# Fold's bias rows: summed by VectorE and spread by products with ones, instead of summed by TensorE

### What does this kernel compute?

```python
def ffn(x):                                   # experts
    scores = einsum('bsd,ed->bse', x, w_gate_router)
    ...                                       # softmax of the top two: weights
    hidden = silu(gate) * up
    return einsum('bsef,edf,bse->bsd', hidden, w_down_proj, weights)

def attn(x):                                  # 16 heads of 128 form one score
    Q = x @ WQ.T + bQ                         # WQ: 2048 x 256
    K = tile(x @ WK.T + bK)                   # WK: 512 x 256, four times over
    V = tile(x @ WV.T + bV)
    scores = einsum('btd,bsd->bts', Q, K)     # causal mask, then softmax
    attn = softmax(scores) / sqrt(128)
    return (attn @ V) @ proj                  # proj: 2048 x 256

x = x + 0.5 * ffn(layernorm(x))
x = x + attn(layernorm(x))
x = x + 0.5 * ffn(layernorm(x))
```

### Which lines change?

The two bias rows are no longer sums of twelve TensorE products each. VectorE sums weight rows times the bias of each partition over the four head groups (add_rows), for the query row, the value row and the value row's router columns. ScalarE and VectorE split the 522 columns once, and TensorE adds over the partitions with a matrix of ones, two products for each row. The statistics of the attention's first four tiles move ahead of these sums in the last chunk, the normalisation behind the weighing of its third block. GpSimd splits proj as before, but wk, wq, wv and proj_r only once the normalisation is done.

```diff
--- before.py
+++ after.py
@@ -375,7 +375,7 @@
             raw_dn = fold.aw["raw_dn"]
             fold.parts_in((h_hi, h_lo), (xt_hi, xt_lo))
             raw_rt = sb("raw_rt", [P, KD, E])
-            fold.router_in(raw_rt, (xt_hi, xt_lo), sb)
+            fold.router_in(raw_rt, raw_gu, (xt_hi, xt_lo), sb)
             x_in = prep.x_in
             gate_in = [sem("gate0_in"), sem("gates_in")]
             up_in = [sem("up0_in"), sem("ups_in")]
@@ -485,9 +485,11 @@
                         nc.gpsimd.memset(as_f32(fold.ones), 1.0).then_inc(fold.ones_set, 1)
             prep.token_weights(pool, CHUNKS - 1, wb_made)
             if load is not None:
-                for n in ("proj", "bv", "bq", "wk", "wq", "wv", "proj_r"):
+                fold.part_low(pool, "proj")
+                after.rstd_of(pool, 0)
+                pool.wait_ge(after.xn_done, 1)
+                for n in ("wk", "wq", "wv", "proj_r"):
                     fold.part_low(pool, n)
-                after.rstd_of(pool, 0)
 
         @block.scalar
         def _(act):
@@ -532,9 +534,7 @@
                     fold.router_high(act)
                     for k in range(KD):
                         fold.proj_t_high(act, k, misc_ps)
-                    fold.part_high(act, "bv", [(att_in, 16 * 9)])
-                    fold.part_high(act, "bq", [(bq_folded, R - 1)])
-                    fold.part_high(act, "wk", [(wk_ready, 2), (dn_made, CT * (CHUNKS - 1))])
+                    fold.part_high(act, "wk", [(att_in, 16 * 9), (wk_ready, 2), (dn_made, CT * (CHUNKS - 1))])
                     fold.part_high(act, "wq", [(folded, R - 1)])
                 silu(c, 2)
                 if not last and prep.carried is None:
@@ -549,6 +549,8 @@
                     fold.part_high(act, "wv", [(att_in, 16 * 9), (fold.proj_r_made, 1)])
                     fold.part_high(act, "proj_r", [(fold.proj_r_done, 1)])
                 hi(c, par, 4)
+                if last and fold is not None:
+                    fold.rows_high(act)
                 silu(c, 5)
                 hi(c, par, 5)
 
@@ -656,10 +658,17 @@
                         prep.xt_low(dve, c + 1, 1 - par, k // (CT // KD), misc_ps)
                 if last and fold is not None:
                     fold.proj_t_low(dve, 1, misc_ps)
+                    for sem_, value in ((att_in, 16 * 9), (bq_folded, R - 1), (wk_ready, 2), (folded, 2 * (R - 1))):
+                        dve.wait_ge(sem_, value)
+                    after.statistics(dve, 0)
+                    fold.query_row(dve)
+                    fold.value_row(dve)
                 if not (isinstance(c, int) and c + 2 >= CHUNKS):
                     prep.statistics(dve, c + 2)
                 gate_up(c, 2)
                 weigh(c, 2)
+                if last and fold is not None:
+                    after.normalise(dve, 0)
                 gate_up(c, 3)
                 low(c, par, 2)
                 weigh(c, 3)
@@ -667,6 +676,7 @@
                     prep.top_two(dve, c + 1, misc_ps)
                 elif fold is not None:
                     fold.proj_routed(dve, misc_ps)
+                    fold.value_logits_row(dve)
                 gate_up(c, 4)
                 low(c, par, 3)
                 weigh(c, 4)
@@ -724,8 +734,7 @@
             chunk(CHUNKS - 1, 1, False, True)
             low(CHUNKS - 1, 1, FB - 1)
             if fold is not None:
-                after.statistics(dve, 0)
-                after.normalise(dve, 0)
+                fold.rows_low(dve)
                 fold.dve(dve, ident)
             else:
                 for k in range(CT - KD, CT):
@@ -896,21 +905,24 @@
         self.y_bias, self.v_bias = sb("y_bias", [P, KD]), sb("v_bias", [P, self.SHIFT + 1])
         self.made, self.high, self.pad = sem("fold_made"), sem("fold_high"), sem("fold_pad")
         self.parts = {n: (sb(f"{n}_hi", [P, NG, c], F32R), sb(f"{n}_lo", [P, NG, c], F32R))
-                      for n, c in (("proj", XW), ("bv", 1), ("bq", 1))}
+                      for n, c in (("proj", XW),)}
         hi, lo = self.parts["proj"]
         self.parts["proj"], self.parts["proj_r"] = (hi, lo), (hi[:, :, D:XW], lo[:, :, D:XW])
         self.proj_r = sb("proj_r", [P, NG, E])
-        names = ("wk", "wv", "wq", "proj", "bv", "bq", "proj_r")
+        names = ("wk", "wv", "wq", "proj", "proj_r")
         self.diag = sb("fold_diag", [P, D])
         self.row_made, self.row_read = sem("row_made"), sem("row_read")
         self.ones_set, self.router_summed = sem("router_ones_set"), sem("router_summed")
         self.centred, self.router_hi_done, self.router_lo_done = (sem(f"router_{n}") for n in ("centred", "hi_done", "lo_done"))
         self.proj_t_made, self.proj_t_hi_done, self.proj_t_lo_done = (sem(f"proj_t_{n}") for n in ("made", "hi_done", "lo_done"))
         self.proj_r_made, self.proj_r_done = sem("proj_r_made"), sem("proj_r_done")
+        self.rows_done, self.rows_hi_done, self.rows_lo_done = sem("rows_done"), sem("rows_hi_done"), sem("rows_lo_done")
         self.part_hi, self.part_lo = ({n: sem(f"{n}_{which}_done") for n in names} for which in ("hi", "lo"))
 
     def parts_in(self, h, xt):
 
+        c0 = NG * (self.KW + D)
+        self.rows_hi, self.rows_lo = (t[:, 0, :, :].rearrange("p f n -> p (f n)")[:, c0:c0 + self.KW + XW] for t in h)
         for n, c0, c in (("wk", 0, self.KW), ("wq", NG * self.KW, D)):
             self.parts[n] = tuple(t[:, 0, :, :].rearrange("p f n -> p (f n)")[:, c0:c0 + NG * c]
                                   .rearrange("p (g d) -> p g d", g=NG) for t in h)
@@ -918,10 +930,6 @@
 
     def raw(self, n):
 
-        if n == "bv":
-            return self.aw[n][:, :].rearrange("p (g o) -> p g o", o=1)
-        if n == "bq":
-            return self.aw[n][:, 0, :].rearrange("p (g o) -> p g o", o=1)
         if n == "proj_r":
             return self.proj_r[:, :, :]
         return self.aw[n][:, :, :]
@@ -930,8 +938,9 @@
         hi, lo = self.parts[n]
         return (hi[:, :, 0:D], lo[:, :, 0:D]) if n == "proj" else (hi[:, :, :], lo[:, :, :])
 
-    def router_in(self, raw_rt, xt, sb):
-
+    def router_in(self, raw_rt, raw_gu, xt, sb):
+
+        self.rows = raw_gu[:, :, :].rearrange("p k n -> p (k n)")[:, 0:self.KW + XW]
         self.proj_t_hi, self.proj_t_lo = (t[:, 0, :, :] for t in xt)
         ones = sb("ones", [P, P], F32R)
         self.ones = ones[:, :]
@@ -999,6 +1008,40 @@
         parts = bank[:, 0:NG * 2 * E].rearrange("p (g a e) -> p g e a", a=2, e=E)
         self.nc.vector.tensor_reduce(self.proj_r[:, :, :], parts, AX.X, ALU.add).then_inc(self.proj_r_done, 1)
 
+    def add_rows(self, dve, out, weights, scale):
+
+        for g in range(NG):
+            if g == 0:
+                ins = self.nc.vector.tensor_scalar(out, weights(g), scale(g), None, ALU.mult)
+            else:
+                dve.wait_ge(self.rows_done, self.rows_n)
+                ins = self.nc.vector.scalar_tensor_tensor(out, weights(g), scale(g), out, ALU.mult, ALU.add)
+            self.rows_n += 1
+            ins.then_inc(self.rows_done, 1)
+
+    def query_row(self, dve):
+
+        self.rows_n = 0
+        bq, wk = self.aw["bq"], self.aw["wk"]
+        self.add_rows(dve, self.rows[:, 0:self.KW], lambda g: wk[:, g, :], lambda g: bq[:, 0, g:g + 1])
+
+    def value_row(self, dve):
+        bv, proj = self.aw["bv"], self.aw["proj"]
+        self.add_rows(dve, self.rows[:, self.KW:self.KW + D], lambda g: proj[:, g, :], lambda g: bv[:, g:g + 1])
+
+    def value_logits_row(self, dve):
+        bv = self.aw["bv"]
+        dve.wait_ge(self.proj_r_done, 1)
+        self.add_rows(dve, self.rows[:, self.KW + D:], lambda g: self.proj_r[:, g, :], lambda g: bv[:, g:g + 1])
+
+    def rows_high(self, act):
+        act.wait_ge(self.rows_done, 3 * NG)
+        self.nc.scalar.activation(self.rows_hi, self.rows, ACT.Copy).then_inc(self.rows_hi_done, 1)
+
+    def rows_low(self, dve):
+        dve.wait_ge(self.rows_hi_done, 1)
+        self.nc.vector.tensor_tensor(self.rows_lo, self.rows, as_f32(self.rows_hi), ALU.subtract).then_inc(self.rows_lo_done, 1)
+
     def part_high(self, act, n, arrived):
         for summed_or_loaded in arrived:
             act.wait_ge(*summed_or_loaded)
@@ -1023,20 +1066,21 @@
 
         a_ps, b_ps, row_ps, vbias_ps = self.places()
         blocks = [slice(m * P, (m + 1) * P) for m in range(KD)]
-        for n in ("bq", "wk"):
-            pe.wait_ge(self.part_lo[n], 1)
-        group(row_ps, pairs("bq", "wk", lambda x, g: x[:, g, :].broadcast_to([P, P]))).then_inc(self.row_made, 1)
+        pe.wait_ge(self.rows_lo_done, 1)
+        rows = (self.rows_hi, self.rows_lo)
+        group(row_ps, [(self.ones, r[:, 0:self.KW]) for r in rows]).then_inc(self.row_made, 1)
         for gates_and_ups_read in used[0]:
             pe.wait_ge(*gates_and_ups_read)
-        pe.wait_ge(self.part_lo["wq"], 1)
+        for n in ("wk", "wq"):
+            pe.wait_ge(self.part_lo[n], 1)
         for m, d in enumerate(blocks):
```

(4 more changed lines are left out.)

### What did one profiled run look like?

How to read it: one execution, slowest core, us unless ns; L and a number is a source line. 1 busy time by engine, 2 the same in 40 slices (tenths; PEclk the granted TensorE clock), 3 DMA queues, 4 the chain that set the end, 5 groups by cost and what they waited for, 6 DMA issues and landing times.

```text
span 648.3 us, 11295 instructions
## 1 busy us (share of the span) xinstructions
PE 639.7 (99%) x4023; PEld 559.0 (86%) x4023; DVE 454.5 (70%) x1271; ACT 239.4 (37%) x515; POOL 132.8 (20%) x263
## 2 busy tenths in 40 slices
PE   8999999999999999999999999999999999999998
PEld 4787888879787899999999998888889889889888
DVE  5977676767747376876876866777776767767553
ACT  5423233332324343434444444343332332333321
POOL 1213040332102323432332322211010110100100
DMA  7480011000000000000000000000000000000001
GB/s 248 135 261 1 2 51 48 2 1 0 1 0 1 1 1 1 2 2 1 1 2 1 2 2 1 1 2 1 8 27 33 1 32 32 0 32 0 33 1 66
DMA packets 17020, 16.73 MB, mean 26 GB/s; under 512 B 1744, under 2 KB 16464, under 8 KB 16976
## 3 DMA queue, kind: packets, MB, share of 16 engines
q1 hardware_dynamic: 15600, 14.33, 6.7%
q10 hardware_dynamic: 1376, 1.84, 0.8%
HBM read 11.96 MB, written 4.19 MB: 25 GB/s over the span
## 4 chain that ended last, share of the span: by engine, by line
PE 90%; DVE 5%; ACT 1%; DMA 1%; issue 1%; ACTq 0%; DVEq 0%
PE s L320 38%; PE q L768 20%; PE q L1517 8%; PE s L1490 7%; PE s L1438 3%; PE q L1438 3%; PE q L1504 3%; PE q L291 2%; DMA moe_raw_gu<-in_w_up 1%; PE q L300 1%; PE q L333 1%; DVE moe_gu L608 1%; DVE moe_hid L614 1%; DVE moe_h_lo L619 1%; PE s L1016 1%
## 5 line engine op out<-in xcount | busy, mean ns | idle before, releaser
L320 PE MATMUL s<-xt_hi,gu_hi 128*128 128x512 f32 x384 | 123.5, 402 | 0.0
L517 ACT ACTIVATE moe_h_hi<-moe_hid 128x512 fp32r<-128x512 f32 x96 | 60.7, 632 | 167.1 <-DVE moe_hid L614 166.7
L320 PE MATMUL s<-xt_lo,gu_hi 128*128 128x512 f32 x384 | 120.9, 395 | 0.1
L320 PE MATMUL s<-xt_hi,gu_lo 128*128 128x512 f32 x384 | 120.6, 395 | 0.0
L608 DVE TENSOR_TENSOR moe_gu<-moe_sg,s 128x512 f32<-128x512 f32 x96 | 65.7, 685 | 72.2 <-PE s L320 40.0
L768 PE MATMUL q<-dn_hi,moe_h_hi 128*128 128x256 f32 x384 | 109.5, 285 | 1.5 <-DVE moe_h_lo L619 1.2
L768 PE MATMUL q<-dn_hi,moe_h_lo 128*128 128x256 f32 x384 | 106.9, 278 | 0.0
L768 PE MATMUL q<-dn_lo,moe_h_hi 128*128 128x256 f32 x384 | 106.9, 278 | 0.0
L320 PEld LDWEIGHTS s<-xt_lo,gu_hi 128*128 128x128 f32 x384 | 72.0, 187 | 17.7 <-DVE xt_lo L248 0.4
L320 PEld LDWEIGHTS s<-xt_hi,gu_lo 128*128 128x128 f32 x384 | 72.0, 187 | 17.5
L320 PEld LDWEIGHTS s<-xt_hi,gu_hi 128*128 128x128 f32 x384 | 68.7, 188 | 15.2 <-issue 0.5
(11 more groups left out here) (228 smaller groups left out, 1064.6 us busy)
## 6 DMA issues: line engine op xcount, KB each, us to landing
x<-in_x SPq DMA_DIRECT2D x7, 512.0 KB, 3.5
out<-x SPq DMA_DIRECT2D x7, 512.0 KB, 2.9
moe_raw_gu<-in_wq SPq DMA_DIRECT2D x3, 512.0 KB, 7.7
moe_raw_gu<-in_proj SPq DMA_DIRECT2D x3, 512.0 KB, 4.7
wq_proj<-in_w_down SPq DMA_DIRECT2D x1, 768.0 KB, 10.8
moe_raw_gu<-in_w_gate ACTq DMA_DIRECT2D x1, 640.0 KB, 7.1
moe_raw_gu<-in_w_up ACTq DMA_DIRECT2D x1, 640.0 KB, 8.9
wk<-in_wk SPq DMA_DIRECT2D x1, 512.0 KB, 4.0
```

Source lines behind the costliest of these rows:

```text
L320: last = self.nc.tensor.matmul(out, self.w[a][:, k, block_of], b[:, par, k, :], start=i == 0, stop=i == len(terms) - 1)
L517: nc.scalar.activation(h_hi[:, par, fb, :], hid[:, fb % 2, :], ACT.Copy).then_inc(hi_done, 1)
```

### How fast was the old version?

| what | value |
|---|---|
| median of three runs | 650.43 us |
| the profiled execution: time / span | 650.07 / 648.3 us |
| TensorE (PE) busy | 639.7 us, 99% of the span |
| VectorE (DVE) busy | 454.5 us, 70% |
| ScalarE (ACT) busy | 239.4 us, 37% |
| GpSimd (POOL) busy | 132.8 us, 20% |
| share of the chain of waits on PE / DVE | 90% / 5% |
| granted TensorE clock, mean | 1.0 of full speed |

### What did the forecast say?

The prediction took TensorE as the limit, running without a stop into the attention. Its costs, net of the products saved, summed as 2.3 + 2 + 4.5 = 8.8 us slower; it forecast 659.5 us, range 654.0 to 663.5.

### What happened to the run time?

New time over old: 1.0142, so slower.

The kernel as changed takes 659.95 us (median of four runs, 659.12 to 660.50) against 650.48 us before: a ratio of 1.0142, 95% interval 1.0129 to 1.0156, or 9.5 us more. The profiled execution took 659.12 us with a span of 657.3 us (650.07 and 648.3 us before). The mean granted clock of TensorE is 0.992 where it was 1.0.

The account below looks back on a forecast made before the run.

Parts of the forecast that it names:

- The saving: TensorE's bias rows: twelve products each (2.9 us for both) become four with ones (0.5 us), so 2.4 us leave TensorE.
- The place of the rows: Head of the fold: TensorE waits for rows_low behind the last block's low part; stop 4.7 us, 2.3 us slower on balance.
- VectorE's longer list: VectorE from 217.84 us: statistics, sums and normalisation ahead of the rows, partly in some 6 us idle; 2 us more.
- GpSimd's splits hold VectorE up: Three weight splits back to back from about 226.6 us hold VectorE's last low parts and logit sums some 4.5 us.
- The strongest way to the other side: Low parts and rows fit VectorE's idle time, ready before TensorE asks; 2.4 us gain remains: 648.0 us; chance of faster 0.03.
- what a stop does to TensorE: After the long stop ahead of the fold, a lower granted clock could add a microsecond; no row showed it.
- later products give nothing back: After the stop of about 11 us, later TensorE products, which were its limit, recover none of the lost time.
- the stop's three terms: TensorE's stop ahead of the fold: 4.7 us waiting for rows, 2 us longer VectorE list, 4.5 us GpSimd splits.

### Why was the prediction right, and which of its steps missed?

The forecast was a slowdown to 659.5 us, within 654.0 to 663.5; the kernel takes 659.95 us. The main cause of the measured outcome is that TensorE now stands still for 11.8 us ahead of the fold, waiting for the bias rows' low part, which VectorE makes last in its list. Against the 20 products saved (2.4 us) this decides the sign.

- **The saving.** Twelve products for each row become two: 2.4 us were predicted. Twenty products at the usual pace of 0.12 us are 2.4 us. Right.
- **The place of the rows.** The prediction said that the stop would be 4.7 us even if nothing else moved, as VectorE makes the rows' low part only after the last block's low part, and that this would be 2.3 us slower on balance. With the sums cut to one term and GpSimd's splits to one column for each head group, the stop was 4.8 us: right. The kernel took 653.56 us, 3.2 us more than before and not 2.3: the lower clock behind the stop, below, is not in that balance.
- **VectorE's longer list.** 2 us were predicted. With the splits short, cutting the sums took the stop from 6.6 to 4.8 us: 1.8 us. Right. (VectorE's idle time that the prediction put at some 6 us adds up to 6.9 us in the trace before.)
- **GpSimd's splits hold VectorE up.** 4.5 us were predicted; making the splits short took 5.2 us off the stop and 4.7 us off the time (659.95 to 655.27 us), with VectorE's own list untouched. Sums and splits overlap: with the sums cut first, the stop fell by 3.8 us to 8.0, and the splits were then worth 3.2 us. So 5.2 us is what the splits cost beside the full sums, not a share of their own. The splits began at 225.0 us and not at 226.6 us as predicted, and what they held was one low part and two of the four short sums, not the last low parts, which kept their usual time. A low-part subtraction with two operands in SBUF took 2.58 us beside a split and 0.69 us without; a sum over 8 columns 1.49 us against 0.23 us; a gate-up with one operand in PSUM took 0.68 us both beside a split and without. Of the same thing the Trainium skill says ("GPSIMD Engine Reference", in the table of its first section) that GpSimd shares its SBUF interfaces with VectorE and contends with VectorE's instructions that have two SBUF inputs or run in a two-port mode. The trace agrees for the two-input ones; the short sum that took 1.49 us has one tensor input, and whether it ran in such a mode no run here shows.
- **The strongest way to the other side** was that rows and low parts would fit into VectorE's idle time, for 648.0 us. VectorE's timeline as changed marks no idle time from 216.8 to 234.9 us, and even with sums and splits both cut short the rows came 4.8 us after TensorE asked.
- **The step that was mis-sized: what a stop does to TensorE.** The prediction left a lower clock out of its sum ("could add a microsecond"). The granted clock fell to 0.5 (1.2 GHz) within the stop and stayed there for 3.2 us after it; the first 15 products came every 0.21 us instead of 0.12. The fold, with 20 products fewer, took 7.9 us from its first product to the transposes where the pace of before gives 8.6 - 2.4 = 6.2 us: 1.6 us lost. The stop need not be long for it: behind the 4.8 us stop of the kernel with sums and splits cut short the clock was at 0.5 as well, and the fold took 8.5 us, over 2 us lost. That the idle time is the cause of the lower clock no run here isolates: 45 products put into the stop ended 1.95 us too early and the clock still fell later. The Trainium skill ("TensorE: Matmul & The Clock Gate", section "What's actually happening") has the clock at either 1.2 or 2.4 GHz according to how busy the array has lately been, and the trace agrees with these two levels.
- **The step that missed: "later products give nothing back".** They gave a little back. In the second experts phase five chunks took 129.9 us instead of 130.6 us; so they did, with 129.9 to 130.2 us, in the profiled executions of all six kernels that had a stop, and 130.7 us in that with the new order alone, which had none. Why the pace is better is not settled. The profiled execution as changed also was 1.0 us ahead before it came to any changed instruction, which differs from run to run (0.0 to 1.0 us in the profiled executions of seven changed kernels).

The sum of the traces is then 11.8 (stop) - 2.4 (products) + 1.6 (clock) = 11.0 us at the transposes, less 1.0 us of head start and 0.8 us of pace, which makes 9.2 us against 9.0 us between the two spans. So the predicted 659.5 us came out close because an omitted cost of 1.6 us and an omitted 0.8 us in return are small and opposite, and the stop's three terms, 11.2 us by the prediction's figures, measured 11.8. Part of this is luck. The prediction's terms add up to 8.8 us, which is 659.2 us; the other 0.3 us of the forecast stand in no term.

What of the change was harmless: the new order of statistics, normalisation and splits, put alone into the kernel before, takes 650.55 us (ratio 1.0001, 0.9992 to 1.0011). There the splits hold VectorE up by only 0.3 us, and TensorE does not wait for its list. In the changed kernel the longer list runs into the splits, and TensorE waits for its end. Whether the splits in their old place would have spared the changed kernel their cost was not run. And moving the rows behind A and B in TensorE's list, with all work kept, gives 655.31 us: half of the loss goes. TensorE then waits 5.6 us for the gate-up of the fifth of the six blocks, which the same late list holds up and whose PSUM bank A needs.

### What carries over to other kernels?

Before work is moved from the engine that sets the time to one that is 70% busy, look up where the bound engine will ask for the result and what stands ahead of it in the other engine's list: here a saving of 2.4 us bought a stop of 11.8 us, and 3.5 us of the stop's floor of 4.8 us could be read from two timestamps of the trace before (TensorE's asking at 229.45 us, the end of the last low part at 232.97 us). Check also which instructions of a third engine run beside the new work: VectorE's subtractions and sums in SBUF stood until GpSimd's 2.4 us instructions had ended, even where they had only 8 columns. An order of GpSimd's splits that was free of cost beside VectorE's short list (ratio 1.0001) was worth 4.7 us beside the longer list that TensorE waited for. Costs of this kind overlap, so a kernel with one of them cut short does not give its share of the whole: cut them in both orders. When the loss is at the head of a stage, see whether the next product would have waited for the same list before reordering it.

### What did the runs show of the hardware?

- In these traces a VectorE instruction with its tensors in SBUF that met a running GpSimd subtraction of 1024 or 1032 columns was not slowed down in proportion but ended just behind that instruction's end (0.55 us behind for 512 columns, 0.03 us for 8 columns), while instructions with one operand in PSUM kept their time. Three different instructions (512 columns, 8 columns, 8 columns), of 0.69, 0.23 and 0.25 us on their own, took up to 2.86, 1.54 and 2.33 us. A semaphore is not involved, so the chain of waits calls it "issue", and the instruction's own time contains it. GpSimd's side pays too: its subtraction over 1024 columns, 2.40 us otherwise, took 2.84 us where VectorE's low part was made beside its start.
- In the one execution profiled with 9.7 us of products with ones put into the stop and 1.95 us of idle time behind them, TensorE still had its full clock when the fold began, and kept it for another 1.5 us of continuous products; only then it fell to 0.5 for 3.3 us. So a slow phase can lie well behind the gap that goes before it. That the gap caused it, rather than the products with ones, was not tested, and two other executions of the same kernel have a mean clock of 1.0, so the phase need not come.
